# A decoder block's relative scores kept in scratch by query, four heads side by side

**Profiler page.** How to read it: one execution, slowest core, us unless ns; L and a number is a source line. 1 busy time by engine, 2 the same in 40 slices (tenths; PEclk the granted TensorE clock), 3 DMA queues, 4 the chain that set the end, 5 groups by cost and what they waited for, 6 DMA issues and landing times. The chain is left out here.

```text
span 1599.5 us, 27130 instructions
## 1 busy us (share of the span) xinstructions
PE 1499.5 (94%) x9291; PEld 1111.2 (69%) x9291; DVE 811.1 (51%) x1507; ACT 766.9 (48%) x2048; POOL 224.4 (14%) x306
## 2 busy tenths in 40 slices
PE   4999999995998999999999989899999999999998
PEld 4888887874555555555555545788888788888887
DVE  5767655554444444444444445565455454544444
ACT  3646563333776666666666663442322322223232
POOL 1000000002332222222223323310000000000000
PEclk9999998997999999999999999999999999999999
DMA  5444527986787888877777886412020100201010
GB/s 151 159 150 141 186 103 257 365 287 192 240 253 247 261 261 257 259 254 247 247 247 247 257 286 191 141 49 73 1 80 1 61 20 1 80 0 67 0 41 14
DMA packets 170328, 254.79 MB, mean 159 GB/s; under 512 B 60482, under 2 KB 89282, under 8 KB 170254
## 3 DMA queue, kind: packets, MB, share of 16 engines
q1 hardware_dynamic: 170254, 253.80, 49.1%
HBM read 187.41 MB, written 66.36 MB: 159 GB/s over the span
## 5 line engine op out<-in xcount | busy, mean ns | idle before, releaser
L1862 ACT ACTIVATE p_h_hi<-p_ph,p_b_col 128x512 fp32r<-128x512 f32 (+2 forms) x112 | 72.1, 643 | 295.7 <-PE p_ph L61 295.6
L1435 ACT ACTIVATE p_rel_sc<-p_rel_sc,p_nmax 100x100 f32<-100x100 f32 x496 | 179.9, 365 | 40.5 <-DVE p_nmax L1516 40.5
L1925 DVE SCALAR_TENSOR_TENSOR arena<-p_po,p_gts,arena 128x512 f32<-128x512 f32 x180 | 134.9, 750 | 112.9 <-PE p_po L61 112.3
L1684 PE MATMUL p_px<-p_cn,p_gt 128*100 128x512 f32 (+1 forms) x384 | 182.3, 612 | 0.1
L59 PE MATMUL p_ph<-p_xnt_hi,p_w_lo 128*128 128x512 f32 (+2 forms) x448 | 168.6, 376 | 7.2 <-PEq L1319 4.2
L1660 PE MATMUL p_pup<-p_ct,p_xnt 128*100 128x360 f32 (+1 forms) x512 | 164.3, 473 | 9.2 <-ACT p_xnt L1463 7.2
L60 PE MATMUL p_ph<-p_xnt_lo,p_w_hi 128*128 128x512 f32 (+2 forms) x448 | 165.8, 370 | 0.0
L61 PE MATMUL p_ph<-p_xnt_hi,p_w_hi 128*128 128x512 f32 (+2 forms) x448 | 165.7, 370 | 0.0
L59 PE MATMUL p_po<-p_w_hi,p_h_lo 128*128 128x512 f32 x400 | 156.8, 392 | 2.1 <-DVE p_h_lo L1899 2.1
L60 PE MATMUL p_po<-p_w_lo,p_h_hi 128*128 128x512 f32 x400 | 155.8, 390 | 0.0
L61 PE MATMUL p_po<-p_w_hi,p_h_hi 128*128 128x512 f32 x400 | 155.8, 390 | 0.0
(11 more groups left out here) (237 smaller groups left out, 2927.6 us busy)
## 6 DMA issues: line engine op xcount, KB each, us to landing
p_ct<-in_ctx_t SPq DMA_DIRECT2D x32, 1444.0 KB, 7.7
p_cn<-in_ctx_n SPq DMA_DIRECT2D x32, 1280.0 KB
rel_scratch<-p_rs SPq DMA_DIRECT2D x10, 2000.0 KB, 8.4
p_rel_sc<-rel_scratch SPq DMA_DIRECT2D x128, 156.2 KB
p_w_raw<-in_w SPq DMA_DIRECT2D x32, 256.0 KB, 2.9
p_xt<-in_x SPq DMA_DIRECT2D x8, 800.0 KB
xn_scratch<-p_xn SPq DMA_DIRECT2D x8, 800.0 KB
q_scratch<-p_q SPq DMA_DIRECT2D x8, 800.0 KB, 3.6
```

What stands on the lines that cost most here:

```text
L1435: last = nc.scalar.activation(sc[:, h, :], sc[:, h, :], ACT.Exp, bias=nmax[:, h:h + 1], scale=SCALE, accum_out=sums[:, h:h + 1])
L1684: last = nc.tensor.matmul(p_x2[0:T, :], gt[0:r, c, :], cn[par][0:r, c, :], start=c == 0, stop=c == CC - 1)
L1862: nc.scalar.activation(h_hi[:, slot(e, j), 0:n], p_h[j][:, 0:n], ACT.Gelu, bias=bias)
L1925: nc.vector.scalar_tensor_tensor(out=dst, in0=p_o[u % 3][:], scalar=gts[g.par][:, t, e:e + 1], in1=acc[:, t, :], op0=ALU.mult, op1=ALU.add ...
```

**Starting point.**

| | us |
|---|---|
| time, median of 3 runs | 1604.32 (1601.27 to 1605.88) |
| the profiled execution, own time | 1601.29 |
| its span in the profile | 1599.5 |
| TensorE (PE) busy | 1499.5 (94%) |
| VectorE (DVE) busy | 811.1 (51%) |
| ScalarE (ACT) busy | 766.9 (48%) |
| GpSimd (POOL) busy | 224.4 (14%) |
| bytes moved | 254.79 MB, 159 GB/s |
| packets under 512 bytes | 60482 of 170328 |

**Reference program.**

```python
q, k, v = ...                              # 32 batches, 16 heads, 100 positions, 32 wide
rel_pos = rel_emb[dist]                    # by query and key
scores = jnp.einsum('bhqd,bhkd->bhqk', q, k)
scores = scores + jnp.einsum('bhqd,qkd->bhqk', q, rel_pos)
scores = scores / np.sqrt(HEAD_DIM)
attn = jax.nn.softmax(scores, axis=-1)
local_ctx = jnp.einsum('bhqk,bhkd->bhqd', attn, v)
combined = gate * local_ctx + (1.0 - gate) * global_attn
x = x + (combined @ Wo.T + bo)
x = x + gelu(layernorm(x) @ ctx.T) @ ctx
x = x + experts(layernorm(x))
```

**Change tried.** The scratch goes from (4 head rows, 128, query x key) to (128, query x head row x key). A store of ten queries writes one run of 16,000 bytes a partition where it wrote four of 4,000. The load of a batch is one transfer of 400 pieces of 1,600 bytes where it was four transfers of 400 pieces of 400 bytes each. The SBUF tile `rel` is held as (query, o, h, key), so the add reads it with a stride; the PSUM side and the result of the add keep their layout. The two copies out of PSUM write, for each query, two head rows of 100 keys.

```diff
-        rel_d = dram("rel_scratch", (HP, P, T * T))
+        rel_d = dram("rel_scratch", (P, T * HP * T))
...
-        self.rel, self.sc = (pair[0:T, n * NH * T:(n + 1) * NH * T].rearrange("q (h k) -> q h k", h=NH) for n in (0, 1))
+        self.rel = pair[0:T, 0:NH * T].rearrange("q (o h k) -> q o h k", o=HG, h=HP)
+        self.sc = pair[0:T, NH * T:2 * NH * T].rearrange("q (h k) -> q h k", h=NH)
...
-        rs = sb("rs", [P, NS, HP, QS * T])
+        rs = sb("rs", [P, NS, QS, HP, T])
...
-                    sp.dma_start(rel_d[:, :, n * QS * T:(n + 1) * QS * T].rearrange("h p f -> p h f"),
-                                 rs[:, n % NS, :, :]).then_inc(st[n % NS], DMA)
+                    sp.dma_start(rel_d[:, n * QS * HP * T:(n + 1) * QS * HP * T],
+                                 rs[:, n % NS].rearrange("p q h k -> p (q h k)")).then_inc(st[n % NS], DMA)
...
-                copy(rs[:, n % NS, hs, o:o + QB * T], pr[:, hs, 0:QB * T]).then_inc(ok, 1)
+                copy(rs[:, n % NS, o:o + QB, hs, :],
+                     pr[:, hs, 0:QB * T].rearrange("p h (q k) -> p q h k", q=QB)).then_inc(ok, 1)
...
-                    for n in range(HP):
-                        heads = row(rel_d[n].rearrange("(o b) f -> b o f", b=B), b)
-                        sp.dma_start(rel[:, n * HG:(n + 1) * HG, :],
-                                     heads.rearrange("o (q k) -> q o k", q=T)).then_inc(ld_rel, DMA)
+                    heads = row(rel_d.rearrange("(o b) f -> b o f", b=B), b)
+                    sp.dma_start(rel.rearrange("q o h k -> q o (h k)"),
+                                 heads.rearrange("o (q f) -> q o f", q=T)).then_inc(ld_rel, DMA)
...
-                        dve.wait_ge(ld_rel, HG * DMA * (b + 1))
+                        dve.wait_ge(ld_rel, DMA * (b + 1))
...
-                            nc.vector.tensor_tensor(sc[:, h, :].rearrange("q h k -> q (h k)"), p_s[n][0:T, 0:HP * T],
-                                                    rel[:, h, :].rearrange("q h k -> q (h k)"), ALU.add).then_inc(add_ok, 1)
+                            nc.vector.tensor_tensor(sc[:, h, :], p_s[n][0:T, 0:HG * T].rearrange("q (o k) -> q o k", o=HG),
+                                                    rel[:, :, n, :], ALU.add).then_inc(add_ok, 1)
```

More of the change, by code:

```diff
@@ L513, in load_rel @@
         sp.wait_ge(self.wolo_ok, 1)
-        for n in range(HP):
-            heads = rel_d[n].rearrange("(o b) f -> b o f", b=B)[0]
-            sp.dma_start(self.rel[:, n * HG:(n + 1) * HG, :],
-                         heads.rearrange("o (q k) -> q o k", q=T)).then_inc(self.ld_rel, DMA)
+        heads = rel_d.rearrange("(o b) f -> b o f", b=B)[0]
+        sp.dma_start(self.rel.rearrange("q o h k -> q o (h k)"),
+                     heads.rearrange("o (q f) -> q o f", q=T)).then_inc(self.ld_rel, DMA)
     def scores(self, pe, qt, kt, bank):
@@ L528, in add @@
     def add(self, dve, bank):
-        dve.wait_ge(self.ld_rel, HG * DMA)
+        dve.wait_ge(self.ld_rel, DMA)
         for n in range(HG):
@@ L532, in add @@
             dve.wait_ge(self.qk_ok, n + 1)
-            self.nc.vector.tensor_tensor(self.sc[:, h, :].rearrange("q h k -> q (h k)"), bank[0:T, n, 0:HP * T],
-                                         self.rel[:, h, :].rearrange("q h k -> q (h k)"), ALU.add).then_inc(self.add_ok, 1)
+            self.nc.vector.tensor_tensor(self.sc[:, h, :], bank[0:T, n, 0:HG * T].rearrange("q (o k) -> q o k", o=HG),
+                                         self.rel[:, :, n, :], ALU.add).then_inc(self.add_ok, 1)
     def peak(self, dve):
@@ L1109, in read_out @@
                 hs = slice(half * HALF, (half + 1) * HALF)
-                n, o = e // (QS // QB), e % (QS // QB) * QB * T
+                n, o = e // (QS // QB), e % (QS // QB) * QB
                 eng.wait_ge(r_ok, e + 1)
```

**After the run.** The edit cost 2.2% of the run time.

| | before | after |
|---|---|---|
| time, us | 1605.1 (1601.27 to 1610.67) | 1640.1 (1637.9 to 1644.35) |
| ratio | 1 | 1.0218 (95%: 1.0182 to 1.0255) |
| span of the profiled execution | 1599.5 | 1638.0 |
| TensorE busy, 9291 matmuls both | 1499.5 | 1521.7 |
| packets, MB | 170328, 254.79 | 127128, 254.79 |

The kernel is 35 us slower. A step is the time between the first and the last issue of L1334, divided by its 30 intervals: (962.7 - 368.6) / 30 = 19.80 us after.

The account below looks back on a forecast made before the run. TensorE's idle time of about 35 us was taken to bound the gain. 28 us in the mix stage and 1.5 before it gave 1604.3 - 29.5 = 1574.8, so 1575 us, range 1563 to 1593.

Parts of the forecast that it names:

- The relate stage: Stage before the mix stage, TensorE busy 40.00 of 40 us: copies move the same elements, stores the same bytes, nothing expected.
- 1 to 2 us won around the first loads: Around the wait for the first batch's relative scores, before the mix stage: 1 to 2 us, entered as 1.5.
- The queue's hold at the load: Mix stage: four transfers hold the issuing queue 4 x 2.33 = 9.3 us a step; one should free most of it.
- an early x: Mix stage: x, last in the queue, lands well before its add; the softmax multiply starts some 3 us earlier.
- TensorE's 35 us of idle time in the stage: Mix stage: TensorE busy 93.77 of 100 us, so 562 us hold some 35 us idle, taken to bound the gain.
- the 28 us to be won in the mix stage: Mix stage, 30 steps: 28 us taken of the 31 us of idle time that late loads explain.
- strongest other side: Mix stage: bytes in flight hold the queue, x no earlier, copies and adds half as slow again; near 1616 us; slower 0.04.
- slower copies and adds: Within the other side: new order adds 0.6 us to each of 20 VectorE copies, 12 us; adds slow likewise.

**Why the prediction was wrong.**

The prediction was 1575 us (1563 to 1593) against 1605 before; the time is 1640.1 us, a ratio of 1.0218 (1.0182 to 1.0255).

**What held.** The relate stage was forecast unchanged, with 1 to 2 us won around the first loads: the copies out of PSUM take 1200 ns as before, TensorE is busy for 40.00 of 40 us, the strided adds take 565 ns (564 before), and batch 1's load starts 2.4 us earlier. The queue's hold at the load did fall, from 9.3 to 0.47 us a step.

**The step that failed** is the one from the queue's hold to an early x: "One transfer with a quarter of the pieces should free the queue for most of the 9.3 us. x then lands well before its add". The prediction read the hold as the price of 1,600 pieces. It was back-pressure. The 82 rows at the end of a batch's context go to two of the 16 transfer engines, whose work makes up the whole step of 19 us. When only these rows were loaded as 80 and 2, in the kernel before, its four transfers held the queue for 0.32 us each instead of 2.33, and the time fell to 1559.3 us. That gain (a ratio of 0.9728) is even larger than what was forecast, but it belongs to another transfer than the one that the diff changes. It also passes what the prediction took for a bound, TensorE's 35 us of idle time in the stage: the 30 steps got 45.8 us shorter (562.2 to 516.4), with TensorE's own busy time 13.5 us lower in the whole program. In the kernel after, the two engines are loaded as before: the hold only moved to the transfers behind, GpSimd waited 413.8 us for x instead of 400.4, and the 28 us to be won in the mix stage were never on offer. The prediction named this as its strongest other side ("the hold merely moves to the context loads and x is no earlier"), gave it little chance, and priced it by slower copies and adds, which did not come; its 1616 us was too low.

**Where the 35 us come from.** The main cause is that the load became one transfer that passes over the queries once. In the four transfers of the kernel before an engine writes 1,600 bytes to a query's partition and goes on, over all its queries four times; in one it writes all 6,400 at one visit. The kernel before with its four transfers made one, same layout and same 400-byte pieces, took 1647.6 us, 2.8% more. The new layout with four transfers took 1599.7 us with 400-byte pieces (no loss) and 1612.1 us with 1,600-byte pieces; with two transfers it took 1622.1 us. So stores, copies and add cost nothing that can be measured, and the size of a piece some 10 us at most (a ratio of 1.0064). Four transfers as such are no cure: cut by query, where each query is still visited once, they took 1670.8 us. The loss is paid at the transfer engine that lands last: its relative scores take 3.88 us in 40 pieces (3.67 in 160), its context pieces 105 ns each instead of 86, and its step 20.25 us instead of 19.03. Over 30 steps this is 36.6 us; between the first and the last of those loads' issues the trace has 31.9 us more, and 9.0 us behind them.

**TensorE's clock reads as an echo.** From 480 to 520 us TensorE was busy for 33.83 of 40 us at a granted clock of 0.87 (35.90 at 1.00 before), that is partly at the lower of its two levels, 1.2 GHz, behind longer idle time; the same 9291 matmuls took 22 us more in all. It goes with the wait for transfers: in the kernel before with the 82 rows spread TensorE was busy for 98 of 100 us at 1.00.

**What stays open.** Why one visit of 6,400 bytes is dearer than four of 1,600. That several engines meet on the way into the same part of SBUF, and meet for longer, fits (with the same pieces confined to 20 or 30 partitions a transfer the kernel took 1670.8 us, and 1,600-byte packets 106 ns instead of 89), but no record names what they meet at, and number of passes and bytes a visit were not varied apart. Nor was the order of reading in DRAM: a longer visit also changes what is read from which places there before the engine goes on. Jumps between pieces as such are not the cost, as the new layout read in 400-byte pieces jumps 5 MB from piece to piece too, and took 1599.7 us; but in 1,600-byte pieces the kernel without jumps (1612.1 us) was also the faster one. Nor is it settled why one engine lags by 10 us after the change. The lag alone is not what costs: it stayed at 9.4 us in the kernel with four transfers by head group, which took 1612.1 us, and with 1,200 small pieces added behind the load it fell to 4.7 us while the time rose to 1655.6. Whether one transfer still costs once the 82 rows are spread is open too: with both, two executions took 1551.5 and 1561.1 us, level with the 1559.3 us of the kernel before with the rows spread, and three took 1579.0 to 1599.4 us.

**What to carry to other kernels.**

When a transfer holds the issuing queue for long, first ask which transfer engine is full, and look at every load's number of rows: one whose rows have no large divisor up to 16 (82 gives 2) loads few engines and can set the pace for all, as here, where cutting it into 80 and 2 rows was worth 2.7%. Fewer and larger pieces are no gain in themselves, and fewer transfers can be a loss: with the same 400-byte pieces, one pass over the partitions took 2.8% longer than four. Judge a load by its last landing, not by its median one or by the time at which it was issued.

**What the hardware showed that was not expected.**

- 40 pieces of 1,600 bytes kept the lagging engine as long (3.88 us) as 160 pieces of 400 bytes (3.67 us), although the commonest time of a 1,600-byte packet is 67 ns and that of a 400-byte one 24, that is 2.7 us against 3.8.
- The 81 context pieces of 2,048 bytes that the diff does not touch took the lagging engine 86 ns each before (the commonest packet of that size takes 84), 105 after, and 126 with the relative scores in four transfers by query. A transfer's price depended on how another one was cut.
- The profile's mean busy share of the 16 engines, 0.80 and 0.77, does not show that one or two of them set the pace: with the 82 rows spread the same figure went to 0.91 and the time down by 2.7%.
